# VectorE's sorts signal by their own instructions, on two semaphores in turn

**Profiler page.** One profiled execution on the slowest core, in us unless ns is written; L12 is line 12 of the kernel. 1 busy time (PEld: TensorE's weight loads), 2 busy tenths in 40 slices (PEclk: granted clock), 3 DMA queues, 4 the chain that ended last, 5 costly groups with the idle time before them and its releaser, 6 DMA issues. The chain is left out here.

```text
span 20174.1 us, 549455 instructions
## 1 busy us (share of the span) xinstructions
PE 16643.0 (82%) x137424; PEld 9071.6 (45%) x137424; DVE 17984.6 (89%) x94498; ACT 14339.2 (71%) x35671; POOL 9610.0 (48%) x18053
## 2 busy tenths in 40 slices
PE   7888788888888888888888888888888888888888
PEld 6767444444444444444444444444444444444444
DVE  3443999999999999999999999999999999999998
ACT  2222677777777777777777777777777777777777
POOL 0000455555555555555555555555555555555555
PEclk8888888888888888888888888888888888888888
DMA  1000000000000000000000000000000000000000
GB/s 40 26 24 25 5 5 5 5 5 5 5 5 5 5 5 5 5 5 5 5 5 5 5 5 5 5 5 5 5 5 5 5 5 5 5 5 5 5 5 4
DMA packets 520433, 145.91 MB, mean 7 GB/s; under 512 B 439995, under 2 KB 507926, under 8 KB 516694
## 3 DMA queue, kind: packets, MB, share of 16 engines
q1 hardware_dynamic: 516886, 106.31, 2.8%
HBM read 76.98 MB, written 29.20 MB: 5 GB/s over the span
## 5 line engine op out<-in xcount | busy, mean ns | idle before, releaser
L914 ACT ACTIVATE space<-bank,hrow 128x384 f32<-128x384 f32 x12672 | 7101.0, 581 | 406.5 <-PE bank L625 318.2
L1351 DVE FIND_INDEX8 idx<-vals,left 128x8 uint16<-128x192 f32 x17424 | 5919.1, 352 | 2.4 <-issue 0.7
L625 PE MATMUL bank<-ab,spread 128*128 128x192 f16 x25344 | 4692.0, 276 | 1235.6 <-ACT space L914 1178.7
L1348 DVE MAX8 vals<-left 128x8 f32<-128x192 f32 x17424 | 5326.2, 347 | 121.2 <-DVE left L1354 121.1
L1354 DVE MATCH_REPLACE8 left<-vals,left 128x192 f32<-128x192 f32 x15840 | 5309.9, 343 | 0.0
L625 PEld LDWEIGHTS bank<-ab,spread 128*128 128x128 f16 x25344 | 2009.4, 104 | 4799.1 <-ACT space L914 2453.2
L1093 POOL TENSOR_TENSOR space<-space,mask 128x384 f32<-128x384 f32 x3168 | 2883.9, 910 | 2671.9 <-ACT space L920 2671.9
L636 PE MATMUL zbank<-space,xbd 128*32 128x192 f32 x50688 | 3843.1, 380 | 0.4 <-ACT space L914 0.3
L910 ACT ACTIVATE mask<-bank,hrow 128x384 bf16<-128x384 f32 x3168 | 1845.5, 583 | 2026.4 <-PE bank L620 2025.9
L620 PE MATMUL bank<-low,spread_l 128*128 128x192 f16 x12672 | 1878.4, 280 | 1542.0 <-ACT low L901 1210.0
L620 PEld LDWEIGHTS bank<-low,spread_l 128*128 128x128 f16 x12672 | 1134.5, 107 | 2412.1 <-ACT space L914 1725.2
(11 more groups left out here) (166 smaller groups left out, 23955.4 us busy)
## 6 DMA issues: line engine op xcount, KB each, us to landing
space<-in_x SPq DMA_DIRECT2D x64, 594.0 KB, 4.0
xbd<-xn_scratch SPq DMA_DIRECT2D x1584, 6.0 KB, 1.7
h_scratch<-hout SPq DMA_DIRECT2D x64, 148.5 KB
ht<-h_scratch SPq DMA_DIRECT2D x99, 96.0 KB, 1.9
xn_scratch<-xn SPq DMA_DIRECT2D x99, 96.0 KB, 1.6
hres<-h_scratch SPq DMA_DIRECT2D x99, 96.0 KB, 2.9
out<-ot SPq DMA_DIRECT2D x99, 96.0 KB, 1.6
edn<-in_ed_w SPq DMA_DIRECT2D x2, 1152.0 KB
```

Source lines behind the costliest of these rows:

```text
L625: ins = mm(banks[1 + n % 2][:, i * D:(i + 1) * D], spread[:, g % HALFG, :], ab[:, par, g // HALFG, :, :].rearrange("p e k -> p (e k)"), st ...
L914: af(onehot[:, j, :], src, ACT.Relu, bias=hrow[:, 0:1]).then_inc(s_oh, 1)
L1348: ve.max(v[e], src[e]).then_inc(dch, 1)
L1351: ve.max_index(idx[:, par, e, 8 * r:8 * r + 8], v[e], src[e]).then_inc(dch, 1)
```

**Timings so far.**

| what | value |
|---|---|
| time, median of 3 | 20171.23 us (20166.11 to 20177.13) |
| profiled execution: its time, its span | 20175.85 us, 20174.1 us |
| VectorE (DVE) busy | 17984.6 us, 89% |
| TensorE (PE) busy | 16643.0 us, 82% |
| ScalarE (ACT) busy | 14339.2 us, 71% |
| GpSimd (POOL) busy | 9610.0 us, 48% |
| 10,000 to 14,000 us: busy DVE, PE, ACT, POOL | 3800.21, 3284.16, 3057.76, 2111.30 us |
| granted TensorE clock in that stretch | 0.86 of full speed |

**Task.**

```python
for i in range(E):
    gate_feature = hidden_states * pe[i] @ gate_w + gate_b
    gate_weight, gate_idx = jax.lax.top_k(gate_feature, K)
    gate_weight = jax.nn.softmax(gate_weight, axis=-1)
    gathered = jnp.take_along_axis(hidden_states, gate_idx, axis=-1)
    y = y + _moe_mlp(gathered * gate_weight, eg_w[i], eu_w[i], ed_w[i])
```

**Change tried.** Two chain semaphores take the place of one: sorts of even pairs count on the first, those of odd pairs on the second, and each is cleared in round 1 of a sort on the other. The last two index searches of a sort raise `s_so` themselves (by two a pair), where VectorE waited for them and then raised it by one. The semaphore `s_gu`, which VectorE raised after it had waited for all of round 0, is gone with its wait in ScalarE's `gate`; `exps` of a pair, which stands before `gate` in ScalarE's order, waits for the whole sort. At the start `gate(2, 0)` moves behind `exps(0, 0)`.

```diff
--- before.py
+++ after.py
@@ -229,7 +229,7 @@
         s_pt = sem("pe_turned")
         s_gw = sem("gates_made")
         s_lb = sem("ln_b_through_m1")
-        dch = sem("vector_chain")
+        dchs = [sem("vector_chain0"), sem("vector_chain1")]
         ach = sem("scalar_chain")
         pch = sem("pool_chain")
         dgo = sem("vector_started")
@@ -277,7 +277,6 @@
         s_res = sem("residual_loaded")
         s_g = sem("gate_features")
         s_gs = sem("gate_features_copied")
-        s_gu = sem("gate_features_used")
         s_so = sem("sorted")
         s_ex = sem("exp_done")
         s_er = sem("exp_sum_inverted")
@@ -874,12 +873,11 @@
 
             def gate(P, par):
                 act.wait_ge(s_g, P + 1)
-                act.wait_ge(s_gu, P + 1)
                 af(gs[:, par, :, :].rearrange("p a d -> p (a d)"), banks[0][:, 0:2 * D],
                    ACT.Copy).then_inc(s_gs, 1)
 
             def exps(P, par):
-                act.wait_ge(s_so, P + 1)
+                act.wait_ge(s_so, P * 2 + 2)
                 af(nmax[:, :, :].rearrange("p e o -> p (e o)"), vals[:, par, :, 0], ACT.Copy,
                    scale=-1.0).then_inc(ach, 1)
                 act.wait_ge(ach, 1)
@@ -1016,9 +1014,9 @@
             turned(0, xT)
             gate(0, 0)
             gate(1, 1)
-            gate(2, 0)
             act.sem_clear(ach)
             exps(0, 0)
+            gate(2, 0)
             shift_high(0, 0)
             square_low(0, 0)
 
@@ -1057,7 +1055,7 @@
 
             def indices(P, par):
 
-                start(s_so, P + 1)
+                start(s_so, P * 2 + 2)
                 pl.tensor_scalar(hq[:, :, :], idx[:, par, :, :], -(GL - 1) / 2.0, 1.0 / GL,
                                  ALU.add, ALU.mult).then_inc(pch, 1)
                 pl.tensor_scalar(idf[:, :, :], idx[:, par, :, :], 0.0, 1.0, ALU.add, ALU.mult).then_inc(pch, 1)
@@ -1197,16 +1195,17 @@
         def _(dve):
             ve = nc.vector
             made = [0]
+            chain = [0]
 
             def link(ins):
 
                 made[0] += 1
-                ins.then_inc(dch, 1)
-                dve.wait_ge(dch, made[0])
+                ins.then_inc(dchs[chain[0]], 1)
+                dve.wait_ge(dchs[chain[0]], made[0])
 
             def new_chain():
                 made[0] = 0
-                dve.sem_clear(dch)
+                dve.sem_clear(dchs[chain[0]])
 
             def start(s, value):
                 dve.wait_ge(s, value)
@@ -1333,8 +1332,10 @@
 
             def sort(P, par, slots):
 
-                new_chain()
+                chain[0] = par
+                made[0] = 0
                 base = 0
+                dch = dchs[par]
                 if not (isinstance(P, int) and P < 2):
                     dve.wait_ge(s_ex, P * 2 - 2)
                     dve.wait_ge(s_il, P - 1)
@@ -1342,26 +1343,23 @@
                 for r in range(ROUNDS):
                     src = [gs[:, par, e, :] if r == 0 else left[:, e, :] for e in range(2)]
                     v = [vals[:, par, e, 8 * r:8 * r + 8] for e in range(2)]
+                    last = r == ROUNDS - 1
                     for e in range(2):
                         if r:
                             dve.wait_ge(dch, replaced - 1 + e)
                         ve.max(v[e], src[e]).then_inc(dch, 1)
                     for e in range(2):
                         dve.wait_ge(dch, base + 1 + e)
-                        ve.max_index(idx[:, par, e, 8 * r:8 * r + 8], v[e], src[e]).then_inc(dch, 1)
-                    if r < ROUNDS - 1:
+                        ins = ve.max_index(idx[:, par, e, 8 * r:8 * r + 8], v[e], src[e])
+                        ins.then_inc(s_so if last else dch, 1)
+                    if not last:
                         for e in range(2):
-                            ins = ve.match_replace(left[:, e, :], v[e], src[e], LOW).then_inc(dch, 1)
-                        base += 6
-                        if r == 0:
-                            dve.wait_ge(dch, base)
-                            dve.sem_inc(s_gu, 1)
-                    else:
-                        base += 4
-                        dve.wait_ge(dch, base)
-                        dve.sem_inc(s_so, 1)
+                            ve.match_replace(left[:, e, :], v[e], src[e], LOW).then_inc(dch, 1)
+                    base += 2 if last else 6
                     made[0] = base
                     replaced = base
+                    if r == 1:
+                        dve.sem_clear(dchs[1 - par])
                     for f in slots.get(r, ()):
                         f()
                     base = made[0]
@@ -1389,10 +1387,11 @@
                 ve.tensor_scalar(yz[:, :], banks[7][:, 0:D], y_mv[:, 0:1], y_rs[:, :],
                                  ALU.subtract, ALU.mult).then_inc(s_yz, 1)
 
+            chain[0] = 0
             new_chain()
-            dve.sem_inc(s_gu, 2)
             tile_stats(0)
             normalise(0)
+            dve.sem_clear(dchs[0])
             sort(0, 0, {})
 
             def tile(t):
```

**Predicted.** VectorE, sorting almost without a break from about 2,080 us, was taken as the bound; a saving of 0.92 us a sort, cut to 0.85 and then 0.72 us (570 us), gave 19,600 us, between 19,460 and 19,830.

**After the run.** New time over old: 0.9632, so faster.

| kernel | median, us | lowest to highest | ratio to before, 95% interval |
|---|---|---|---|
| before | 20171.51 | 20166.11 to 20177.13 | 1 |
| after | 19431.25 | 19424.63 to 19440.5 | 0.9632 (0.9617 to 0.9646) |

The change takes off 740.3 us, 3.7%; over 792 sorts that is 0.935 us each. The forecast of 19,600 us was 169 us too high, and its range ended at 19,460 us. (The medians here are of four runs each, the one ahead of three.)

A forecast was written before the change was run, and what follows sets the result against it.

The forecast's parts named there:

- two deductions: From the gaps' 0.92 us a sort: to 0.85 us for waits that stay, then to 0.72 us for the chain.
- That VectorE bounds the stage: From about 2,080 us on VectorE sorts almost without a break and bounds the kernel; 175 sorts in 4,000 us, 22.86 us each.
- The gaps' price: At a sort's end and after round 0, removed waits and regained overlap save 0.68 + 0.24 = 0.92 us a sort, 729 us.
- The step from 0.92 to 0.85 us: At a sort's start, remaining waits stand behind a 0.35 us search that hides most of them: 0.85 us, 673 us.
- The step from 0.85 to 0.72 us: ScalarE's wait for the sort's signal, 0.91 us a sort, is all the chain's room, part unreal: 0.72 us, 570 us.
- the gap once a tile: Where the loop goes round, in 22 of 175 sorts, about 3.6 us; expected to stay but for the removed wait.
- The strongest way to the other side: The chain of TensorE and ScalarE, fed less evenly, takes over with 0.1 us more a pair: 20,250 us; slower at 0.02.

**Why the prediction was wrong.**

The direction and the mechanism held, the size did not: 570 us were forecast and 740 us came off, because the forecast took two deductions from the price of the gaps that the kernel did not pay. The main cause of the gain is that VectorE, which set the pace of the experts' stage, no longer stands at two places of each sort for its own last writes. Its idle time at those places fell by 618.8 us (886.0 to 267.2 us) and its busy time by 141.9 us of overlap won back, against a difference of spans of 740.2 us. With the wait after round 0 alone put back the kernel took 19612.53 us (181 us more than the changed kernel), and with the wait at the end of a sort alone kept 19991.17 us (560 us more).

**That VectorE bounds the stage: right.** It was busy for 3800.21 of 4,000 us before and for 3928.06 after. The wait after round 0, put back, cost it 195 us of idle time and lost overlap, and 181 us of that came back in the time. The bound ends soon after, though: 1,536 us of work taken out beyond the change brought only 275 us.

**The gaps' price, 0.68 + 0.24 = 0.92 us a sort, 729 us: right, and a little short.** This price came from the idle time at the two places (the end of a sort and after its round 0) and from the overlap of 0.09 us that neighbours without a wait show. The 0.24 us after round 0 measured 181 and 185 us over 792 sorts (0.23 us), the 0.68 us at the end 560 us (0.71 us). Of the 0.68 us the wait for the last write alone is only a part: with it kept but the signal raised by the searches themselves, and the semaphore cleared elsewhere, the kernel took 19827.88 us, 397 us above the changed kernel (0.50 us a sort). The Trainium skill, page "VectorE: DVE Perf Modes", section "The DRAIN you can't avoid", tells of eight copies that took the same time with a semaphore after each as with one after the last, and says that the semaphore costs nothing extra. Read as a rule for waits, that would make the round-0 wait free. Here every operation of a sort raises a semaphore in both kernels, and a wait for the operation two ahead shows no idle time; but the wait for the operation directly ahead, with the raise behind it, costs 0.23 us a sort, and the measurement decides.

**The step from 0.92 to 0.85 us, for the waits that stay: wrong by all of it.** I kept back 0.07 us a sort, 56 us, for the three waits on other engines and the clear at the start of a sort. After the change an ordinary boundary shows no idle time: the maximum starts 0.27 us after a search of 0.36 us begins, so the three waits and the raise that comes with them cost nothing behind a running search. The clear does not stand there at all: it is in round 1, behind a replacement, and the maxima that follow show 0.0 us of idle time.

**The step from 0.85 to 0.72 us, for the chain of TensorE and ScalarE: wrong, and the largest part of the miss, 103 us.** The chain is the gather of the sorted features by TensorE and ScalarE, which works behind VectorE. I took ScalarE's wait for the sort's signal, 0.91 us a sort, for all of that chain's room, and thought that even part of it would vanish, as ScalarE would then wait for TensorE in its place. The opposite came. With six replacements fewer in each sort the chain did set the pace, at 19156.06 us: 1,020 us under the kernel before, or 1.29 us a sort. As ScalarE's wait for the signal went down from 731.4 us before to 173.4 us after, its longest wait for TensorE (ahead of the mask) went down as well, from 2026.4 to 1906.1 us. These are the rows of the kernel before for the wait for the signal, and then both rows of the kernel after:

```profile
L883 ACT ACTIVATE nmax<-vals 128x2 f32<-128x2 f32 x792 | 161.1, 203 | 731.4 <-DVEq L1362 730.4
```

```profile
L881 ACT ACTIVATE nmax<-vals 128x2 f32<-128x2 f32 x792 | 159.1, 201 | 173.4 <-DVE idx L1353 169.9
L908 ACT ACTIVATE mask<-bank,hrow 128x384 bf16<-128x384 f32 x3168 | 1848.8, 584 | 1906.1 <-PE bank L619 1903.8
```

TensorE's own matmuls, 137,424 in both kernels, took 16643.0 us before and 16330.1 us after, at a mean granted clock of 0.858 and then 0.874. So the room was larger than the row of the wait, and 0.92 us a sort fitted into it.

**That the gap once a tile, where VectorE's loop goes round, would stay but for the removed wait: the sign right, the size low.** It went from 3.63 us to 2.73 us, by 0.90 us where the ordinary gap lost 0.59 us of idle time. Over 96 such gaps the further 0.31 us are 30 us. A reading that fits is that VectorE's sequencer now enters the branch while the last search, 0.35 us, is still running; that was argued, not isolated.

**The sum.** The two deductions, 56 and 103 us, make 159 of the 170 us that were missed. The gaps at 729 us, with the 30 us at the loop and without the 17 us that VectorE's waits for GpSimd's roots grew by, come to 742 us; 740 us were measured.

The strongest way to the other side, that the chain of TensorE and ScalarE takes over and the kernel gets slower, did not happen: in the stretch from 10,000 to 14,000 us ScalarE still waited for 35 of 182 sorts. With six replacements fewer the chain did take over, and the kernel was faster still.

One rival reason for the gain was that the sort's signal reaches ScalarE and GpSimd earlier. It fell: with that signal given early, and VectorE alone held until it had come, the kernel took 19827.88 us, 397 us more than the changed kernel. The other 163 us of the 560 us that the end of a sort is worth also lie in VectorE's idle time (158.7 us of it): the gap there is 0.41 us in that kernel and 0.60 us with the old form, in which VectorE raises the signal and clears its semaphore between the wait and the next sort.

**What to carry to other kernels.**

Where one in-order engine sets the pace, price each wait for its own last write as the idle time the trace shows, plus the overlap that neighbours without a wait have (here 0.59 + 0.09 us and 0.15 + 0.09 us), and deduct nothing from it without a row that shows the deduction. Let the last instruction raise the signal itself, and alternate two counters so that a clear needs no wait.

Do not take the time that the next slowest engine waits for the pacing one for all of the room behind it: here 0.91 us a sort was read and 1.29 us was found, as its other waits shrank too. To find the floor, take far more work out of the pacing engine than the change does and see where the time stops.

**What the runs showed of the hardware.**

A wait of VectorE for the operation directly ahead, with one raise behind it, left it idle for 0.15 us and cost 0.09 us of overlap; waits for the operation two ahead, which stand all through a sort, show no idle time.

Raising a semaphore from VectorE's sequencer and clearing another, right after a wait, took about 0.19 us of a boundary together (gap 0.60 us with them, 0.41 us without). In the changed kernel a raise (`dgo`, at the start of each sort) stands behind a running search and a clear (in round 1) behind a running replacement, and the maxima behind both start with no idle time.

TensorE's mean granted clock rose as the kernel got faster: 0.858 before, 0.874 after, 0.883 with six replacements fewer. Seven windows of 1 us of the kernel after show the two levels (busy time and count of PE, PEld, DVE, ACT and POOL, then the clock, the DMA share and GB/s):

```profile
10020.00:10021.00 1.00, 0.65 (x10) 0.16 (x8) 1.00 (x6) 0.95 (x4) 1.00 (x3) 1.00 0.00 0
10021.00:10022.00 1.00, 0.00 (x0) 0.00 (x0) 1.00 (x6) 0.97 (x3) 0.89 (x2) 1.00 0.00 0
10022.00:10023.00 1.00, 0.58 (x4) 0.56 (x5) 1.00 (x7) 0.66 (x2) 0.00 (x0) 0.67 0.00 0
10023.00:10024.00 1.00, 1.00 (x12) 0.38 (x10) 1.00 (x8) 0.64 (x2) 0.00 (x0) 0.50 0.00 0
10024.00:10025.00 1.00, 1.00 (x11) 0.68 (x4) 1.00 (x5) 0.91 (x3) 0.00 (x0) 0.50 0.03 8
10025.00:10026.00 1.00, 1.00 (x4) 0.31 (x3) 1.00 (x7) 0.47 (x1) 0.91 (x1) 0.62 0.06 16
10026.00:10027.00 1.00, 1.00 (x11) 0.48 (x12) 1.00 (x7) 0.58 (x1) 0.00 (x0) 1.00 0.00 0
```

In this one place, after TensorE had stood idle between two pairs (0.00 busy from 10,021 to 10,022 us), the clock fell from 1.00, 2.4 GHz, to 0.50, 1.2 GHz, and was back by 10,026 us. If all time is at one of the two levels, which is assumed here, the mean clock gives the share at the lower one as twice what is missing to 1: 28% before, 25% after, 23% with six replacements fewer. How much of the chain's room came from this, and how much from its waits falling in other places, was not separated.
